# Feature pairs numbered around a circle in a DLRM tower: three pair tiles, seven load slots, one dot step per tile, a later second layer

## The chip, the cores and the metric

The kernel runs on one core of one Trainium2 chip. The core has a matrix engine (PE, with its weight loads shown apart as PEld), a vector engine (DVE), a scalar engine (ACT), GpSimd (POOL) and SyncE (SP), and sixteen DMA engines that the queues of SP, ACT and POOL share. The metric is device microseconds (us) of one execution. Beside the runs that are timed, one execution was recorded by the hardware profiler; all rows below come from that one.

## What is computed

A batch of 512 samples, each with 27 embedding rows of 128 values, gathered from 27 tables by index. For each sample all 351 dot products of two different embeddings are formed. The 27 x 128 embedding values, the 351 dots and 16 dense features go through three layers:

```python
e = jnp.stack([tbl_0[ids[:, 0]], ..., tbl_26[ids[:, 26]]], axis=1)     # 512 x 27 x 128
interactions = jnp.einsum('bfd,bgd->bfg', e, e)
flat_interactions = interactions[:, _TRIU_I, _TRIU_J]                  # 351 pairs
h = jnp.concatenate([e.reshape(B, -1), flat_interactions, dense_ctx], axis=1)
h = jnp.maximum(h @ W_top1 + b_top1, 0.0)                              # 3823 -> 512
h = jnp.maximum(h @ W_top2 + b_top2, 0.0)                              # 512 -> 256
y = h @ W_top3                                                         # 256 -> 1
```

All data is fp32. A product of layer 1 or 2 is made of three matmuls in a fast format: both operands are split in a high and a low part, and high x high, high x low and low x high are summed.

## The kernel before

The batch is cut into four tiles `t` of 128 samples, and the 27 features into nine groups of three (`GF`), so there are 36 steps `n` in an order written by hand (`SEQ`): tiles 0 and 1 interleaved at first, then tile 2, then tile 3. Eight groups of each tile are gathered by POOL, three indirect DMAs per group (L277), into six row slots; the ninth group (`GX`) is looked up by PE out of tables loaded in chunks ("t" chunks), in the first steps (L481).

Each engine runs its own list; semaphores tie them. In step `n` PE transposes the gathered rows of group `n` (L469), then sums the three features of group `n-1` into layer 1 (`sum_feature`, L491, nine matmuls of 128x512). ACT copies the transposed group twice: into `emb_sm`, sample by sample (L293), and as the high part `emb_hi` (L298); DVE makes the low part `emb_lo` (L368).

Weights come through `w_raw`, a ring of `W_SLOTS` = 5 slots of 256 KB, in the order of `SPLITS`; SP issues load `n` when DVE has finished load `n - 5` (L224); ACT makes `w_hi` (L306) and DVE `w_lo` (L373). There are 39 such loads: six table chunks, 27 embedding blocks, four blocks of pair rows (`w_rest`), two of layer 2.

What follows the last group of a tile is placed by `after(n, k)`, k steps behind it:

- k = 1 and 2: PE makes the dots of a tile in two halves (`interact`, L522), 64 small matmuls each, which the profile records as 128 instructions and 128 weight loads. DVE copies each half to `dots` (`copy_dots`, L392).
- SP then stores `dots` to DRAM in four column blocks (`store_dots`, L208) and reads them back transposed, pair by pair, into `z` (`load_block`, L215). A z tile has 128 rows of pairs; `BLOCKS` cuts the 27 x 27 square into four rectangles, so there are NZ = 4 z tiles with some pairs unused. SP does this in order, and the same queue carries the 16 dense rows (L247).
- k = 5: DVE splits z into high and low, two tiles at a time (`split_z`, L403 and L405). k = 6: PE sums the z tiles into layer 1 (`sum_pairs_and_dense`), three matmuls each, and ACT applies relu (`finish_h1`, L320).
- k = 7: PE transposes the result (L544), ACT and DVE split it (L327, L415). k = 8: PE runs layer 2 (`second_layer`, L555, 12 matmuls); k = 9: DVE finishes (L425, L427).

For tile 3 these steps come behind the loop, in the last trip. `HELD` = 11 features are held back from the loop: one is summed before the first half of the last dots, three between the halves, seven behind them while the dots travel to DRAM and back. There ACT issues half of the stores and loads. Layer 2 of tile 2 falls at n = 34, before the last group is transposed, and its PE work waits for DVE's `h1t_lo` (L551).

Of the kernel before, what the change touches and what calls it, by code (L numbers as in the profile page):

```python
# [4 lines left out]
P = 128  # L5
B, F, D = 512, 27, 128
NDENSE = 16
# [6 lines left out]
W_SLOTS = 5  # L14
# [21 lines left out]
HELD = 11  # L36
FIRST_HALF = 1
BETWEEN = 3
BLOCKS = ((0, 11), (11, 18), (18, 23), (23, 27))
NZ = len(BLOCKS)  # L40
AUX = 1 + NDENSE
ROW0 = (0, 0, 0, AUX)
# [13 lines left out]
for n_ in range((NA - 3) // 2):  # L56
    more = (("w", 3 + 2 * n_), ("w", 4 + 2 * n_)) + ((("t", 3 + n_ // 2),) if n_ in (0, 2, 4) else ())
# [4 lines left out]
assert all(e * (e - a) + r <= P for (a, e), r in zip(BLOCKS, ROW0))  # L62
# [19 lines left out]
def build(nc, ids, ids_t, tables, w1_emb, w1_rest, w2, b2, w3, dense_t, scratch, out):  # L82
# [4 lines left out]
    with ctx:  # L87
# [57 lines left out]
        z_zeroed = sem("z_zeroed")  # L145
# [11 lines left out]
        dots_stored = [sem(f"dots_stored{r}") for r in range(NZ)]  # L157
        dense_loaded = sem("dense_loaded")
        z_loaded = [sem(f"z_loaded{h}") for h in range(2)]
# [46 lines left out]
        def store_dots(queue, r):  # L206
            a, e = BLOCKS[r]
            queue.dma_start(scratch[r], dots[:, a:e, :].rearrange("p g i -> p (g i)")).then_inc(dots_stored[r], 16)  # L208

        def load_block(queue, r):  # L210

            a, e = BLOCKS[r]
            pairs, w = e * (e - a), (e - a) * QUAD
            src = bass.AP(tensor=scratch[r].tensor, offset=0, ap=[[QUAD, pairs], [QUAD * w, 4], [1, QUAD]])
            queue.dma_start(z[ROW0[r]:ROW0[r] + pairs, r, :].rearrange("p (j i) -> p j i", j=4),  # L215
                            src).then_inc(z_loaded[r // 2], 16)

        @block.sync
        def _(sp):
# [23 lines left out]
            sp.wait_ge(z_zeroed, 2)  # L243
            for t in range(T):
                if t > 0:
                    sp.wait_ge(z_ready, 2 * t)
                sp.dma_start(z[1:AUX, NZ - 1, :], dense_t[:, t * P:(t + 1) * P]).then_inc(dense_loaded, 16)  # L247
                sp.wait_ge(dots_copied, 2 * (t + 1))
                if t > 0:
                    for h in range(2):  # L250
                        sp.wait_ge(z_loaded[h], 32 * t)
                mine = range(NZ) if t < T - 1 else (0, 2)
                for r in mine:
                    store_dots(nc.sync, r)
                for r in mine:
                    sp.wait_ge(dots_stored[r], 16 * (t + 1))
                    load_block(nc.sync, r)
# [25 lines left out]
        def _(act):  # L283
# [28 lines left out]
            def finish_h1(t):  # L312
                act.wait_ge(h1_done, 2 * (t + 1))
# [31 lines left out]
            for h in range(2):  # L345
                act.wait_ge(z_loaded[h], 32 * (T - 1))
            store_dots(nc.scalar, 1)
            store_dots(nc.scalar, 3)
            act.wait_ge(z_ready, 2 * (T - 1))
            for r in (1, 3):  # L350
                act.wait_ge(dots_stored[r], 16 * T)
                load_block(nc.scalar, r)
# [6 lines left out]
        def _(dve):  # L359
            nc.vector.memset(z[:], 0.0).then_inc(z_zeroed, 1)  # L360
            dve.wait_ge(z_zeroed, 1)
            nc.vector.memset(z[0:1, NZ - 1, :], 1.0).then_inc(z_zeroed, 1)
# [23 lines left out]
            def copy_dots(t):  # L386
                if t > 0:
                    for r in range(NZ):
                        dve.wait_ge(dots_stored[r], 16 * t)
# [6 lines left out]
            def split_z(t, h):  # L396
                dve.wait_ge(z_loaded[h], 32 * (t + 1))
                if h == 1:
                    dve.wait_ge(dense_loaded, 16 * (t + 1))
                if t > 0:  # L400
                    dve.wait_ge(h1_done, 2 * t)
                v = slice(2 * h, 2 * h + 2)
# [261 lines left out]
```

## Time and profile before

| | us |
|---|---|
| median of 3 runs | 159.31 (158.86 to 159.49) |
| the profiled execution, its own time | 157.72 |
| its span in the profile | 155.8 |
| PE busy | 139.2 (89% of the span) |
| PE weight loads busy | 108.6 (70%) |
| POOL busy | 95.4 (61%) |
| DVE busy | 78.0 (50%) |
| ACT busy | 61.8 (40%) |
| mean DMA rate | 127 GB/s |

The busy time of an engine is the time in which it has an instruction in flight. PE's matmuls overlap, so its 89% does not mean that it works at its peak; where it stands still is read from the idle times of the timeline. In 40 slices of the span PE's row is at 9 from a fifth of the span to nine tenths of it, with a thin beginning and a thin end. POOL's row is at 7 or 8 until four fifths, then 0. The granted clock of PE is full in all slices but one.

### The profile page before, as it was taken

To read this page: it belongs to the slowest core of one execution; us is meant where nothing else is said; L and a number is where in the kernel's file an instruction comes from. 1 tells how busy PE (TensorE), PEld (TensorE's weight loads), DVE (VectorE), ACT (ScalarE), POOL (GpSimd) and SP (SyncE) were. 2 spreads that over 40 slices of the span, in tenths; PEclk is the share of its full clock that TensorE was granted. 3 is DMA by queue.
4 is the path that set the end of the run, shared out by engine and by line. 5 is a ranking of instruction groups with operands and counts; after the bars stand their busy time and mean duration, and the time that the engine had idled before them with its cause. 6 is when DMAs were issued, how large, how long until landed. Compare 5 with 4: busy or idle time off the path is not lost.

```text
span 155.8 us, 3824 instructions
## 1 busy us (share of the span) xinstructions
PE 139.2 (89%) x1609; PEld 108.6 (70%) x1609; DVE 78.0 (50%) x148; ACT 61.8 (40%) x132; POOL 95.4 (61%) x103
## 2 busy tenths in 40 slices
PE   2699569998999999899999999999999995999672
PEld 1476347766888876688877888898778884878351
DVE  4999499889567856445114434133133324320312
ACT  3453356664597844542320332344104407200030
POOL 3777777777778877777777777777777740000000
PEclk9999968999999999999999999999999999999999
DMA  4855787768578885362112652121125610004300
GB/s 106 289 117 174 246 273 194 250 197 260 176 218 266 265 266 173 98 163 71 53 55 55 181 99 53 56 60 53 55 55 149 132 53 0 4 4 126 52 4 1
DMA packets 19911, 19.86 MB, mean 127 GB/s; under 512 B 10735, under 2 KB 13619, under 8 KB 19894
## 3 DMA queue, kind: packets, MB, share of 16 engines
q1 hardware_dynamic: 15566, 13.01, 28.1%
q0 software_dynamic: 3072, 6.30, 14.8%
q10 hardware_dynamic: 1256, 0.31, 0.9%
q8 instruction: 13, 0.21, 0.5%
q14 instruction: 4, 0.03, 0.1%
HBM read 17.83 MB, written 1.77 MB: 126 GB/s over the span
## 4 chain that ended last, share of the span: by engine, by line
PE 77%; DVE 9%; DMA 7%; ACT 4%; issue 2%; ACTq 0%; DVEq 0%
PE h_ps L491 48%; PE dot_ps L522 8%; PE dot_ps L481 7%; PE tr_ps L469 6%; PE h_ps L555 4%; DVE w_lo L373 3%; DMA w_raw<-tbl_dram 3%; DMA z<-scratch_dram 2%; DVE w_hi L383 2%; DMA scratch_dram<-dots 2%; DVE emb_lo L368 1%; ACT emb_sm L293 1%; DMA looked_up<-ids_t_dram 1%; PE h_ps L487 1%; ACT emb_hi L298 1%
## 5 line engine op out<-in xcount | busy, mean ns | idle before, releaser
L277 POOL DMA_INDIRECT rows<-tbl_dram,idx x96 | 94.6, 985 | 30.7 <-issue 28.4
L491 PE MATMUL h_ps<-w_hi,emb_hi 128*128 128x512 f32 x108 | 44.9, 416 | 0.3 <-DVE w_lo L373 0.3
L491 PE MATMUL h_ps<-w_hi,emb_lo 128*128 128x512 f32 x108 | 42.6, 395 | 0.0
L491 PE MATMUL h_ps<-w_lo,emb_hi 128*128 128x512 f32 x108 | 42.3, 392 | 0.0
L368 DVE TENSOR_TENSOR emb_lo<-tr_ps,emb_hi 128x384 fp32r<-128x384 f32 x32 | 17.8, 556 | 44.9 <-ACT emb_hi L298 44.8
L293 ACT ACTIVATE emb_sm<-tr_ps 128x384 f32<-128x384 f32 x32 | 17.9, 559 | 48.6 <-PE tr_ps L469 48.6
L373 DVE TENSOR_TENSOR w_lo<-w_raw,w_hi 128x512 fp32r<-128x512 f32 x39 | 25.4, 690 | 2.2 <-ACT w_hi L306 2.2
L306 ACT ACTIVATE w_hi<-w_raw 128x512 fp32r<-128x512 f32 x39 | 22.8, 632 | 8.1 <-DMA w_raw<-tbl_dram 5.3
L491 PEld LDWEIGHTS h_ps<-w_hi,emb_lo 128*128 128x128 f32 x108 | 20.3, 188 | 5.0 <-issue 0.4
L491 PEld LDWEIGHTS h_ps<-w_hi,emb_hi 128*128 128x128 f32 x108 | 20.3, 188 | 4.1 <-DVE emb_lo L368 0.7
L491 PEld LDWEIGHTS h_ps<-w_lo,emb_hi 128*128 128x128 f32 x108 | 20.4, 189 | 3.4
L469 PE MATMUL tr_ps<-ident,rows 128*128 128x128 f32 x96 | 16.3, 280 | 0.0
L298 ACT ACTIVATE emb_hi<-tr_ps 128x384 fp32r<-128x384 f32 x32 | 15.4, 482 | 0.0
L522 PEld LDWEIGHTS dot_ps<-emb_sm 128*32 128x32 f32 x1024 | 11.2, 109 | 5.5 <-issue 4.5
L469 PEld LDWEIGHTS tr_ps<-ident,rows 128*128 128x128 f32 x96 | 12.2, 143 | 3.6 <-issue 0.5
L522 PE MATMUL dot_ps<-emb_sm 128*32 128x27 f32 x1024 | 13.5, 195 | 1.2 <-issue 0.7
L320 ACT ACTIVATE w_raw<-h_ps 128x256 f32<-128x256 f32 x8 | 2.6, 381 | 26.4 <-PE h_ps L491 26.4
L481 PE MATMUL dot_ps<-w_hi 128*128 128x512 f32 x12 | 6.6, 617 | 4.8 <-DVE w_hi L383 4.8
L392 DVE COPY dots<-dot_ps 128x432 f32<-128x432 f32 x8 | 4.8, 602 | 8.9 <-PE dot_ps L522 8.9
L383 DVE TENSOR_SCALAR w_hi<-h_ps,table_row 128x512 fp32r<-128x512 f32 x12 | 8.3, 744 | 1.0 <-PE h_ps L487 1.0
L481 PEld LDWEIGHTS dot_ps<-w_hi 128*128 128x128 f32 x12 | 3.1, 266 | 7.8 <-DVE w_hi L383 7.3
L383 DVE TENSOR_SCALAR w_lo<-h_ps,table_row 128x512 fp32r<-128x512 f32 x12 | 8.3, 739 | 0.0
(53 smaller groups left out, 105.4 us busy)
## 6 DMA issues: line engine op xcount, KB each, us to landing
w_raw<-w_emb_dram SPq DMA_DIRECT2D x27, 256.0 KB, 3.0
w_raw<-tbl_dram SPq DMA_DIRECT2D x6, 256.0 KB, 3.5
rows<-tbl_dram,idx POOLq DMA_INDIRECT x96, 2.7
w_raw<-w_rest_dram SPq DMA_DIRECT2D x4, 256.0 KB, 3.0
scratch_dram<-dots SPq DMA_DIRECT2D x4, 176.0 KB, 2.6
w_raw<-w_dram SPq DMA_DIRECT2D x2, 256.0 KB, 3.8
scratch_dram<-dots SPq DMA_DIRECT2D x3, 112.0 KB, 2.8
scratch_dram<-dots SPq DMA_DIRECT2D x4, 80.0 KB, 2.5
```

Of the source, the lines that this page charges most:

```text
L277: nc.gpsimd.indirect_dma_start(out=rows[:, i % ROW_SLOTS, c, :], out_offset=None, in_=tables[f][:, :], in_offset=bass.IndirectOffsetOnAxis ...
L293: nc.scalar.activation(dst, values(n).rearrange("p f b -> p b f"), ACT.Copy).then_inc(emb_sm_ready, 1)
L298: nc.scalar.activation(emb_hi[:, n % SPLIT_SLOTS, :, :], values(n), ACT.Copy).then_inc(hi_ready, 1)
L306: nc.scalar.activation(split_home(i, w_hi), raw_home(i), ACT.Copy).then_inc(w_hi_ready, 1)
L368: nc.vector.tensor_tensor(emb_lo[:, n % SPLIT_SLOTS, :, :], values(n), emb_hi[:, n % SPLIT_SLOTS, :, :].bitcast(fp32), ALU.subtract).then_ ...
L373: nc.vector.tensor_tensor(split_home(i, w_lo), raw_home(i), split_home(i, w_hi).bitcast(fp32), ALU.subtract).then_inc(w_lo_ready, 1)
L383: nc.vector.tensor_scalar(out=ones(q), in0=id_ps[c][:], scalar1=table_row[:, k:k + 1], scalar2=None, op0=ALU.is_equal).then_inc(ones_built, 1)
L469: last = nc.tensor.transpose(tr_ps[i % TR_BANKS][:, c * P:(c + 1) * P], rows[:, i % ROW_SLOTS, c, :], ident[:])
L481: mm = nc.tensor.matmul(look_ps[c][:], (w_lo if low else w_hi)[:, W0 + half, v], ones(q), start=k == 0 and not low, stop=k == VC - 1 and low)
L491: return nc.tensor.matmul(h1_ps[t % 2][:], lo if m == 2 else hi, (w_lo if m == 1 else w_hi)[:, w, :], start=start and m == 0, stop=stop an ...
L522: last = nc.tensor.matmul(dot_ps[h][QUAD * j:QUAD * (j + 1), i * F:(i + 1) * F], emb_sm[:, t % SM_SLOTS, b:b + QUAD], emb_sm[:, t % SM_SLO ...
L555: return nc.tensor.matmul(h2_ps[:, 0:H2], (h1t_lo if m == 2 else h1t_hi)[:, c, :], (w_lo if m == 1 else w_hi)[:, NW + c // 2, v], start=c ...
```

## The change

1. Pairs are numbered around a circle: feature f is paired with f+1, ..., f+13 (mod 27). 27 x 13 = 351, so each pair comes once, and nine features fill 117 of the 128 rows of a z tile: three z tiles (NZ = 3) instead of four. The 11 spare rows of two of them take the dense features and the bias row. There is one weight block less (`w_rest` 3 instead of 4), so 38 loads. 
2. `dots` is stored in two halves of 64 partitions, each by two DMAs: all 27 columns, and columns 0 to 12 once more behind them, so that f+k needs no wrap. The loads are 12 per tile, one per z tile and quarter of the samples, each of 117 pieces of 128 bytes. In the last trip SP has one half and ACT the other.
3. `W_SLOTS` goes from 5 to 7.
4. `interact` runs both halves of a tile in one step (k = 1) and `copy_dots` at k = 1.
5. `split_z` works tile by tile; `h1_done` counts once per tile.
6. Layer 2 of tile 2 and its finish leave the loop: PE does it behind the last dots, and `HELD` is 10, so that six features follow it. DVE's `finish(2)` stands between `copy_dots(3)` and `split_z(3)`.
7. z is set to one once, where it was zeroed and one row set.

```diff
-W_SLOTS = 5
+W_SLOTS = 7
-HELD = 11
+HELD = 10
-BLOCKS = ((0, 11), (11, 18), (18, 23), (23, 27))
+KD = (F - 1) // 2
+NZ = 3
+FR = F // NZ
+PAIRS = FR * KD
...
+        def store_dots(queue, q):
+            v = slice(q * P // 2, (q + 1) * P // 2)
+            queue.dma_start(scratch[v, 0:F * QUAD], dots[v, :, :]...).then_inc(dots_stored[q], 16)
+            queue.dma_start(scratch[v, F * QUAD:], dots[v, 0:KD, :]...).then_inc(dots_stored[q], 16)
+        def load_pairs(queue, r, j):
+            w = (F + KD) * QUAD
+            src = bass.AP(tensor=scratch.tensor, offset=(j * QUAD + r * FR) * w + (r * FR + 1) * QUAD,
+                          ap=[[w + QUAD, FR], [QUAD, KD], [1, QUAD]])
+            queue.dma_start(z[0:PAIRS, r, j * QUAD:(j + 1) * QUAD], src).then_inc(z_loaded[r], 16)
...
-                mine = range(NZ) if t < T - 1 else (0, 2)
+                mine = range(2) if t < T - 1 else range(1)
+                for q in mine:
+                    store_dots(nc.sync, q)
+                for q in mine:
+                    sp.wait_ge(dots_stored[q], 32 * (t + 1))
+                for r in range(NZ):
+                    for q in mine:
+                        load_pairs(nc.sync, r, 2 * q)
+                        load_pairs(nc.sync, r, 2 * q + 1)
...
-                if after(n, 2) is not None:
-                    copy_dots(after(n, 2))
+                if after(n, 1) is not None:
+                    copy_dots(after(n, 1))
...
-                for h in range(2):
-                    if after(n, 1 + h) is not None:
...
+                    for h in range(2):
+                        interact(after(n, 1), h)
...
-                if after(n, 8) is not None:
+                if after(n, 8) in range(T - 2):
                     second_layer(after(n, 8))
...
             interact(T - 1, 1)
+            second_layer(T - 2)
```

On PE, from the second layer of tile 2 to the first half of the last dots, the list before reads (L555 is layer 2, L469 the transposes of the last gathered group, L491 one held feature, L522 the dots):

```order
L555 MATMUL h_ps<-w_hi,h1t_hi 128x256
L555 MATMUL h_ps<-w_lo,h1t_hi 128x256
L555 MATMUL h_ps<-w_hi,h1t_lo 128x256 x4
L469 MATMUL tr_ps<-ident,rows 128x128 x3
L491 MATMUL h_ps<-w_hi,emb_hi 128x512
L491 MATMUL h_ps<-w_lo,emb_hi 128x512
L491 MATMUL h_ps<-w_hi,emb_lo 128x512
L522 MATMUL dot_ps<-emb_sm 32x27 x64
```

The same place after the change (L549 are the transposes of the layer-1 result of tile 2, which stood ahead of layer 2 before; L475, L497 and L528 are the L469, L491 and L522 of before):

```order
L549 MATMUL h_ps<-ident,w_raw 128x128 x4
L475 MATMUL tr_ps<-ident,rows 128x128 x3
L497 MATMUL h_ps<-w_hi,emb_hi 128x512
L497 MATMUL h_ps<-w_lo,emb_hi 128x512
L497 MATMUL h_ps<-w_hi,emb_lo 128x512
L528 MATMUL dot_ps<-emb_sm 32x27 x64
```

The twelve matmuls of layer 2 left this place and stand behind the second half of the dots, ahead of the last six features; one feature more stands ahead of L549.

On SP's queue, the round trip of one tile before (dense rows, four stores, four loads):

```order
L247 DMA z<-dense_t_dram 16x128
L208 DMA scratch_dram<-dots 128x352
L208 DMA scratch_dram<-dots 128x224
L208 DMA scratch_dram<-dots 128x160
L208 DMA scratch_dram<-dots 128x128
L215 DMA z<-scratch_dram 121x4x32
L215 DMA z<-scratch_dram 126x4x32
L215 DMA z<-scratch_dram 115x4x32
L215 DMA z<-scratch_dram 108x4x32
```

and after:

```order
L253 DMA z<-dense_t_dram 10x128
L253 DMA z<-dense_t_dram 6x128
L213 DMA scratch_dram<-dots 64x864
L214 DMA scratch_dram<-dots 64x416
L213 DMA scratch_dram<-dots 64x864
L214 DMA scratch_dram<-dots 64x416
L221 DMA z<-scratch_dram 117x1x32 x12
```

The nine issues of a tile became eighteen, all on the same queue; in the last trip SP and ACT have six of the loads each.

## Rows read from the trace of the kernel before

**Rows 1.** The chain of work that ended last: share of the span by engine.
```profile
PE 77%; DVE 9%; DMA 7%; ACT 4%; issue 2%; ACTq 0%; DVEq 0%
```
**Rows 2.** Windows: stretch, length, busy us (count) of PE, PEld, DVE, ACT, POOL; clock, DMA, GB/s.
```profile
75.00:100.00 25.00, 24.80 (x368) 20.34 (x367) 7.33 (x17) 7.69 (x20) 18.90 (x21) 1.00 0.32 82
125.00:145.00 20.00, 17.86 (x331) 14.24 (x329) 4.97 (x12) 3.97 (x10) 1.48 (x2) 1.00 0.16 42
```
**Rows 3.** Timeline of POOL: start, length, line, what, idle before and why.
```profile
49.08 1.42 POOL L277 DMA_INDIRECT rows<-tbl_dram,idx  x1 [0.30 <-issue]
...
118.34 0.95 POOL L277 DMA_INDIRECT rows<-tbl_dram,idx  x1 [0.30 <-issue]
...
125.85 0.94 POOL L277 DMA_INDIRECT rows<-tbl_dram,idx  x1 [0.31 <-issue]
```
**Rows 4.** Landing of the gathers issued at 46.5-50.5, then at 115.8-119.3.
```profile
DMA to landing us min/median/max: 3.2/3.8/4.3
...
DMA to landing us min/median/max: 2.7/3.4/3.6
```
**Rows 5.** Timeline of PE: the transposes of gathered groups 11, 29 and 31.
```profile
53.86 0.49 PE L469 MATMUL tr_ps<-ident,rows 128*128 128x128 f32 x3
...
123.40 0.49 PE L469 MATMUL tr_ps<-ident,rows 128*128 128x128 f32 x3
...
133.43 0.49 PE L469 MATMUL tr_ps<-ident,rows 128*128 128x128 f32 x3
```
**Rows 6.** Timeline of the first 25 us: DVE, SP's queue, PE.
```profile
9.52 0.68 DVE L373 TENSOR_TENSOR w_lo<-w_raw,w_hi 128x512 fp32r<-128x512 f32 x1
...
14.84 0.33 SPq L237 DMA_DIRECT2D w_raw<-tbl_dram  x1
...
20.88 0.71 PE L481 MATMUL dot_ps<-w_hi 128*128 128x512 f32 x1 [3.28 <-DVE w_hi L383]
```
**Rows 7.** Timeline of the dots: tile 0's second half, then tile 2's first half.
```profile
63.41 0.26 PE L522 MATMUL dot_ps<-emb_sm 128*32 128x27 f32 x7 [0.67 <-issue]
...
109.94 1.37 PEld L522 LDWEIGHTS dot_ps<-emb_sm 128*32 128x32 f32 x123 [0.36 <-issue]
109.94 1.82 PE L522 MATMUL dot_ps<-emb_sm 128*32 128x27 f32 x128
```
**Rows 8.** Chain in order of time (start, length, what): three features and tile 2's four z tiles.
```profile
123.89 4.88 PE h_ps L491 x21
```
**Rows 9.** Timeline from the layer-1 result of tile 2 to the last dots.
```profile
129.63 0.60 PE L544 MATMUL h_ps<-ident,w_raw 128*128 128x128 f32 x4
...
130.33 0.66 ACT L327 ACTIVATE h1t_hi<-h_ps 128x256 fp32r<-128x256 f32 x2
130.87 0.64 ACT L293 ACTIVATE emb_sm<-looked_up 128x384 f32<-128x384 f32 x1
...
131.40 0.52 ACT L298 ACTIVATE emb_hi<-looked_up 128x384 fp32r<-128x384 f32 x1
...
131.90 0.38 PE L555 MATMUL h_ps<-w_hi,h1t_hi 128*128 128x256 f32 x1 [1.67 <-DVE h1t_lo L415]
...
134.56 1.29 PE L522 MATMUL dot_ps<-emb_sm 128*32 128x27 f32 x128
```
**Rows 10.** Chain in order of time: a small load at the start, then the last trip.
```profile
0.75 1.50 DMA looked_up<-ids_t_dram
...
139.56 0.62 DVE dots L392
...
140.20 2.73 DMA scratch_dram<-dots
...
143.40 3.49 DMA z<-scratch_dram
...
147.72 1.66 PE h_ps L491 x6
```
**Rows 11.** Tile z: SP's load issues, ns min/median/max, first and last start.
```profile
L215 SPq DMA_DIRECT2D z<-scratch_dram x14: 251/378/781, 67.1 to 143.3; - x14
```

More of the change, by code:

```diff
@@ L55 @@
 TURNS = ((0, AT_START),)
-for n_ in range((NA - 3) // 2):
-    more = (("w", 3 + 2 * n_), ("w", 4 + 2 * n_)) + ((("t", 3 + n_ // 2),) if n_ in (0, 2, 4) else ())
+for n_ in range((NA - 2) // 2):
+    more = tuple(("w", k) for k in range(3 + 2 * n_, min(5 + 2 * n_, NA))) + ((("t", 3 + n_ // 2),) if n_ in (0, 2, 4) else ())
     SPLITS += more
@@ L156, in build @@
         dots_copied = sem("dots_copied")
-        dots_stored = [sem(f"dots_stored{r}") for r in range(NZ)]
+        dots_stored = [sem(f"dots_stored{q}") for q in range(2)]
         dense_loaded = sem("dense_loaded")
-        z_loaded = [sem(f"z_loaded{h}") for h in range(2)]
+        z_loaded = [sem(f"z_loaded{r}") for r in range(NZ)]
         z_hi_ready = sem("z_hi_ready")
@@ L344, in _ @@
             act.wait_ge(dots_copied, 2 * T)
-            for h in range(2):
-                act.wait_ge(z_loaded[h], 32 * (T - 1))
+            for r in range(NZ):
+                act.wait_ge(z_loaded[r], 64 * (T - 1))
             store_dots(nc.scalar, 1)
[L348 to L352, printed above, removed]
+            act.wait_ge(z_ready, NZ * (T - 1))
+            act.wait_ge(dots_stored[1], 32 * T)
+            for r in range(NZ):
+                load_pairs(nc.scalar, r, 2)
+                load_pairs(nc.scalar, r, 3)
             finish_h1(T - 1)
@@ L387, in copy_dots @@
                 if t > 0:
-                    for r in range(NZ):
-                        dve.wait_ge(dots_stored[r], 16 * t)
+                    for q in range(2):
+                        dve.wait_ge(dots_stored[q], 32 * t)
                 for h in range(2):
@@ L529, in sum_pairs_and_dense @@
                     pe.wait_ge(w_lo_ready, DONE["w", NW - 1])
-                for h in range(2):
-                    pe.wait_ge(z_ready, 2 * t + h + 1)
-                    for r in (2 * h, 2 * h + 1):
-                        for m in range(3):
-                            last = product(t, m, z_hi[:, r, :], z_lo[:, r, :], F + r, False, r == NZ - 1)
-                    last.then_inc(h1_done, 1)
+                for r in range(NZ):
+                    pe.wait_ge(z_ready, NZ * t + r + 1)
+                    for m in range(3):
+                        last = product(t, m, z_hi[:, r, :], z_lo[:, r, :], F + r, False, r == NZ - 1)
+                last.then_inc(h1_done, 1)
             def transpose_h1(t):
@@ L595, in _ @@
                     summed = k + 1
-                for h in range(2):
-                    if after(n, 1 + h) is not None:
-                        if n == LAST[0] + 1:
-                            pe.wait_ge(pads_ready, 1)
-                        interact(after(n, 1 + h), h)
+                if after(n, 1) is not None:
+                    if n == LAST[0] + 1:
+                        pe.wait_ge(pads_ready, 1)
+                    for h in range(2):
+                        interact(after(n, 1), h)
                 if after(n, 6) is not None:
@@ L639 @@
     rest = np.full((NZ, P), -1)
-    for r, (a, e) in enumerate(BLOCKS):
-        rest[r, ROW0[r]:ROW0[r] + e * (e - a)] = pair_row[:e, a:e].reshape(-1)
-    rest[NZ - 1, 1:AUX] = pairs + np.arange(NDENSE)
-    rest[NZ - 1, 0] = pairs + NDENSE
+    f, k = np.arange(F)[:, None], np.arange(1, KD + 1)[None, :]
+    rest[:, :PAIRS] = pair_row[np.minimum(f, (f + k) % F), np.maximum(f, (f + k) % F)].reshape(NZ, PAIRS)
+    for r, row, first, many in DENSE:
+        rest[r, row:row + many] = pairs + first + np.arange(many)
+    rest[NZ - 1, PAIRS] = pairs + NDENSE
     below = np.concatenate([w1[emb_rows:], np.asarray(inputs["b_top1"])[None, :], np.zeros((1, H1), w1.dtype)])
@@ L656 @@
         dram("dense_t_dram", np.asarray(inputs["dense_ctx"]).T),
[L657 to L658 removed]
+        nc.dram_tensor("scratch_dram", (P, (F + KD) * QUAD), mybir.dt.float32, kind="Internal").ap(),
     ]
```

71 lines of the change are left out of this document (27 added, 44 removed).

## The prediction

> **What bounds the kernel now.** I read the chain of waits first: 77% of the span is PE's [rows 1]. Then the stretches: between 75 and 100 us PE is busy 24.80 of 25 us at full clock, POOL 18.90 of 25 [rows 2]. So the middle is PE's list from end to end, and an instruction less there is its time less, as long as nothing else is next in line. The thin ends are other matters. At the start PE stands 3.28 us for a one-hot row that DVE builds late [rows 6]; in the last trip it waits for layer 2's operands [rows 9] and for the round trip of the dots through DRAM [rows 10].
>
> What is next in line is POOL. Its gathers run one after the other, 0.94 us and 0.30 us of issue, and none waits for PE [rows 3]: this chain won't move when PE gets faster. So I ask how early PE could take each group. Group 11's last gather is issued at 49.08 and lands 3.2 to 4.3 us later, so at 52.9 by the middle value; PE takes it at 53.86: about 1.0 us to spare [rows 3 to 5]. Group 29: 118.34 plus 2.7 (the least, as for most gathers late in the run) is 121.0, taken at 123.40: 2.4 us. Group 31, the last: 125.85 + 2.7 = 128.5, taken at 133.43: 4.9 us. These margins are **caps**: PE may run ahead of its old schedule by 1.0 us at group 11, by 2.4 us at group 29, by 4.9 us at group 31.
>
> **The change part by part.** I add up how far PE is ahead of its old schedule, and cut the sum at each cap.
>
> *Seven slots.* The fourth table chunk is load 8. With five slots it waits for the low part of load 3 and is issued at 14.84; with seven it waits for load 1, which DVE did at 9.52 + 0.68 = 10.2 [rows 6]. That is 4.6 us earlier, and DVE's one-hot rows, and PE's 3.28 us of standing, hang behind it. DVE has six low parts in between, so I count 1 to 3 us of the front won. The cap at group 11 leaves 1.0 of it. I take **0.9**, bounds 0.3 and 1.5 (the early loads run beside the gathers, where the 1.42 us of one shows that these are touched [rows 3]). The dropped weight block takes one load, one ACT and one DVE instruction from the same stretch, inside this cap.
>
> *One z tile less.* 21 matmuls take 4.88 us [rows 8], 0.232 each; three fewer per tile are 0.70. Tiles 0 and 1 are summed ahead of group 29: **1.4**. Tile 2 behind it: **0.7**. Tile 3's is in the tail, below.
>
> *Dots in one step.* A half of tile 2's dots takes 1.82 us, and PE's weight loads stand 0.36 us before it [rows 7]. In one step that entry is paid once instead of twice: +0.36 in each of three tiles, +1.1 at most. Against it: in one of eight halves PE stood 0.67 us with no wait of its own ("issue") [rows 7], and 256 matmuls with as many weight loads back to back may starve more often: up to two such stalls per tile, 3 x (0.36 - 1.34) = -2.9. Bounds +1.1 and -2.9; one stall in each step is near the row, 3 x (0.36 - 0.67) = -0.9, and one was there already: I take **0**. The gain would fall to the cap anyway. The Trainium skill, "Runtime: NRT & Kernel Launch", section "Instruction fetch mechanics", says that instructions come in 16 KiB blocks of 256 and that crossing a block is mostly hidden; by it this term would be +1.1, which the cap cuts to 0.1, and by the stall in the row it is below zero.
>
> The earlier dots also make the z tiles of tiles 0 to 2 earlier by some 2.4 us or more (one group of PE's work), which pays for the longer queue on SP (third rival).
>
> Ahead at group 29: 0.9 + 1.4 + 0 = 2.3, just inside the cap of 2.4. After tile 2's sum: **3.0**.
>
> *Layer 2 of tile 2.* Before, PE waited 1.67 us for it, worked until 133.43 (1.53 us), then transposed the last group and began the last dots at 134.56 [rows 5, 9]. Both leave, and one feature (0.70) comes in ahead: PE alone would win 2.5 us. But the dots need the last group's `emb_sm` from ACT, and ACT's list is in order: it first splits the layer-1 result of tile 2. Before: PE's transposes at 129.63, ACT at 130.33, next 130.87, next 131.40 [rows 9]; the last `emb_sm` could follow some 0.4 behind that and take 0.6, so the dots begin at 132.4. With the feature more, 133.1. The gain is 134.56 - 133.1 = **1.45**, and PE then stands about 1 us for ACT. With 3.0 ahead the dots begin at about 130.1; the last gather's floor is 128.5 + (134.56 - 133.43) = 129.6, so it just holds.
>
> *The last trip.* Between first and second half nothing changes. Behind the second half PE has layer 2 (1.5) and six features (4.2), 5.7 us where it had seven features and then stood. The path is the round trip. Before: stores at 140.20, last load landed at 143.40 + 3.49 = 146.89, DVE 0.83 until 147.72, PE 1.66 for six matmuls [rows 10]: 9.2 us in all. After: all stores must land ahead of any load. The second stores had landed by 143.36, 3.2 us after issue; there are 1280 columns to store instead of 864, so 3.2 to 4.7; I take 3.5, since most of a store is latency. Then six loads per queue, five issues ahead of the last at 0.38 each [rows 11]: 1.9 (bounds 1.25 and 3.9). Its landing: 1.5 us for a small load, 3.49 for the last one of before [rows 10]; 15 KB are near the first, I take 1.8. DVE one z tile instead of two: 0.4 to 0.83, taken 0.6. PE three matmuls less: 1.66 - 0.70 = 0.96. Sum 8.8: a gain of **0.4**, bounds -0.9 and +1.1. The first z tile is split some 7 us after the dots, so PE's 5.7 us are covered. The Trainium skill, "DMA: Bandwidth & Descriptors", section "Why a DMA increments its semaphore by 16 and not by 1", says that a DMA is spread over the largest number of engines, 16 at most, that divides the outer sizes of both its sides; for 9 x 13 pieces against 117 rows that is 9. By it the loads have 9/16 of the engines, and the tail's gain would be nearer its lower bound. No row here shows how many engines a load uses.
>
> **How the numbers follow.** 2.3 + 0.7 + 1.45 + 0.4 = 4.85 us off the profiled execution's own 157.72 (155.8 of span and 1.9 around it): 152.9. The median of the runs shown, 159.31, stands 1.59 above that execution; I add it: **154.4**. About 0.5% (0.8 us) is what a measurement of this kernel can tell from no change.
>
> **The rivals.**
> - *POOL's chain gets later.* More weight traffic at the start delays the gathers, and every cap falls. Of the rows, the 1.42 us gather and landings of 3.8 instead of 2.7 stand for it; that the last weight loads end earlier stands against. One us later: 155.4. Chance 0.15.
> - *The dots starve on instructions*, two stalls of 0.67 per step: -2.9, so 157.3. For it: the one stall in the row; against: seven of eight halves without. Chance 0.13.
> - *The loads' issue decides, and it is slower than before.* SP issues 12 loads per tile. In tile 2 the dots begin at 109.94, end 3.6 later, are copied and stored by about 118, and the third z tile is wanted behind three features and two z tiles, at 123.89 + 15 x 0.232 = 127.4 [rows 8]; less 2.4 us for landing and DVE, some 7 us are left, 0.58 per load. The median issue was 0.38, the longest 0.78 [rows 11]. At 0.78 each of three tiles stops PE for 12 x 0.2 = 2.4 us, and the tail loses 5 x 0.4 = 2.0: -9.2 + 4.85, so 163.7. It turns slower from 0.67 per load on: 5 x 0.29 + 36 x 0.09 is the whole gain. Against: the long issues stood behind three big loads each. Chance 0.09.
> - *More than forecast*: gathers earlier since the weight loads end sooner, the last dots at POOL's floor, tail at +1.1: 153.0 to 153.4. Chance 0.05.
> - *No change* that can be told: the front gives nothing, the dots starve, the tail loses. Chance 0.06.
>
> The forecast itself (153.5 to 155.4) has 0.52. Faster by over 0.5%: 0.52 + 0.15 + 0.13 + 0.05 = 0.85; within 0.5%: 0.06; slower: 0.09. The range goes from 152.9 (best caps and tail) to 157.4 (front 0.3, one more stall in each step, tail -0.8; it takes in the starving case).
>
> **What would show it.** Group 11's transposes at 53.0 and group 29's near 121.1, with PE standing for gathers there now and then; the last group's transposes just behind its landing at 128.5; ACT's `emb_sm` as what releases the last dots at about 130; PE standing a us ahead of the first z tile in the last trip; load issues of 0.33 to 0.4. Wrong it would be if PE stood for z in the middle, if "issue" ahead of dots went over 2 us in all, or if gathers ended later than 126.8.

## The result, and the profile after

The changed kernel takes 181.75 us (median of 4 runs, 178.69 to 182.95) where the kernel before, on the same chip, takes 159.09: the ratio is 1.131, interval 1.116 to 1.146. (This ratio and those below are taken over undisturbed runs, so they differ a little from the quotients of the medians.) The forecast was 154.4, faster. It was wrong in sign: the change costs 13%. The profiled execution below took 180.62 us, of which 178.7 are span.

The page of the changed kernel: span, busy time by engine, the granted clock in 40 slices, the chain that ended last by engine, and three groups (line, engine, operation, count | busy us, mean ns | idle before, and what ended it):

```profile
span 178.7 us, 3841 instructions
PE 146.8 (82%) x1597; PEld 111.9 (63%) x1597; DVE 78.0 (44%) x154; ACT 61.4 (34%) x131; POOL 96.0 (54%) x103
PEclk9999999999999999985999997899699996999755
PE 29%; POOL 19%; SPq 17%; DMA 16%; issue 11%; DVE 3%; ACTq 3%; ACT 1%; DVEq 0%
L528 PE MATMUL dot_ps<-emb_sm 128*32 128x27 f32 x1024 | 12.9, 197 | 5.4 <-issue 4.1
L497 PE MATMUL h_ps<-w_hi,z_hi 128*128 128x512 f32 x12 | 6.4, 531 | 13.4 <-DVE z_lo L412 13.4
L410 DVE CAST z_hi<-z 128x128 fp32r<-128x128 f32 x12 | 3.1, 257 | 25.5 <-DMA z<-scratch_dram 25.5
```

Before, 77% of the chain was PE's [rows 1]; now it is 29%, and SP's queue, which did not appear there, has 17%. PE stands 178.7 - 146.8 = 31.9 us, where before it stood 155.8 - 139.2 = 16.6 (page of before). The largest single cause is its wait for z, 13.4 us in the second of the three groups above; before, the same wait was this (us in total, times, longest):

```profile
PE h_ps L491 <- DVE z_lo L405: 1.5, 2, 1.4
```

PE is also busy 7.6 us longer with 12 matmuls fewer. The clock row gives the reason: it falls in five places from 76 us on, and before it fell only near the start (in two slices, to 6 and 8 tenths).

The loads of z by their issues (ns min/median/max, first and last start), to be read against [rows 11]:

```profile
L221 SPq DMA_DIRECT2D z<-scratch_dram x42: 737/737/871, 68.0 to 165.5; - x42
L221 ACTq DMA_DIRECT2D z<-scratch_dram x6: 760/764/871, 161.8 to 165.9; - x6
```

In [rows 11] the median was 378 and the longest 781. Here the shortest is 737.

The chain in order of time (start, length, what) through tile 0's trip, then the last trip:

```profile
58.20 1.01 issue
...
62.08 0.53 SPq L213
62.65 0.59 SPq L214
...
63.92 3.95 DMA scratch_dram<-dots
67.95 0.87 SPq L221
...
75.91 0.74 SPq L221
76.69 2.41 DMA z<-scratch_dram
79.12 0.24 DVE z_hi L410
79.39 0.30 DVE z_lo L412
79.73 1.65 PE h_ps L497 x3
...
82.02 3.72 PE h_ps L497 x9
...
158.03 3.72 DMA scratch_dram<-dots
161.82 0.87 ACTq L221
...
165.13 0.77 ACTq L221
165.93 2.31 DMA z<-scratch_dram
...
168.87 1.66 PE h_ps L497 x3
...
172.28 2.94 PE h_ps L560 x12
```

Between the first and the last row of L221 on SP's queue stand nine more like them, one every 0.78 us; the twelfth is issued inside the 2.41 us that the chain gives to the DMA. So twelve issues take 9.5 us, and PE's sum waits for the last of them. Tiles 1 and 2 read the same, from 96.81 and from 134.01 on.

PE's timeline around that place (start, length of the group, line, what, idle before and why):

```profile
59.21 1.59 PE L528 MATMUL dot_ps<-emb_sm 128*32 128x27 f32 x123 [1.01 <-issue]
...
76.49 0.50 PE L497 MATMUL h_ps<-w_hi,z_hi 128*128 128x512 f32 x1 [2.06 <-DVE z_lo L412]
...
79.73 0.80 PE L497 MATMUL h_ps<-w_hi,z_hi 128*128 128x512 f32 x1 [2.29 <-DVE z_lo L412]
...
84.81 0.63 PE L497 MATMUL h_ps<-w_lo,emb_hi 128*128 128x512 f32 x1
```

The bracket is what PE waited for: z, twice in this tile. The last row is an ordinary matmul of a feature; in the 75 to 100 us of [rows 2] one like it takes 0.39. Here it takes 0.63, because the clock that PE is granted has fallen. Windows of the changed kernel (stretch, length, busy us and count of PE, PEld, DVE, ACT, POOL; clock, DMA share, GB/s):

```profile
75.00:100.00 25.00, 19.60 (x326) 15.71 (x327) 6.68 (x16) 4.83 (x12) 18.90 (x20) 0.86 0.32 85
...
78.60:85.50 6.90, 5.77 (x15) 4.33 (x15) 1.54 (x4) 1.55 (x4) 5.10 (x6) 0.51 0.18 49
...
170.50:178.70 8.20, 4.62 (x19) 3.43 (x18) 1.61 (x5) 1.67 (x5) 0.00 (x0) 0.50 0.01 2
```

Where PE was busy 24.80 of 25 us at clock 1.00 [rows 2], it is busy 19.60 at 0.86. Clock 0.5 is the lower of the two levels, 1.2 GHz. There are five such stretches, and ahead of each PE stood: for z (from 74.4 to 79.7, 106.5 to 108.6, 141.4 to 145.4 and 162.5 to 167.2, with little work in between) or in the dots (124.3 to 126.0). Not every stand is followed by one: behind the 1.38 us in tile 1's dots (until 89.9) the clock row stays at 9.

### The profile page after: what moved, and what is told of

The parts are those of the page before. It is cut to its first block, busy times and chain, and to the rows that moved or that the text cites. A ratio compares the mean times of both kernels' runs of the same rounds, so it can differ in the third digit from the quotient of the medians.

```text
span 178.7 us, 3841 instructions
## 1 busy us (share of the span) xinstructions
PE 146.8 (82%) x1597; PEld 111.9 (63%) x1597; DVE 78.0 (44%) x154; ACT 61.4 (34%) x131; POOL 96.0 (54%) x103
## 4 chain that ended last, share of the span: by engine, by line
PE 29%; POOL 19%; SPq 17%; DMA 16%; issue 11%; DVE 3%; ACTq 3%; ACT 1%; DVEq 0%
POOL rows L287 19%; PE h_ps L497 16%; SPq L221 14%; DMA scratch_dram<-dots 8%; PE dot_ps L528 7%; DMA z<-scratch_dram 5%; PE h_ps L560 2%; ACTq L221 2%; SPq L213 2%; PE tr_ps L475 2%; DMA rows<-tbl_dram,idx 2%; DVE dots L400 1%; DMA idx<-ids_dram 1%; SPq L214 1%; PE h_ps L549 1%
## 5 line engine op out<-in xcount | busy, mean ns | idle before, releaser
L497 PE MATMUL h_ps<-w_hi,emb_hi 128*128 128x512 f32 x108 | 47.1, 436 | 0.0
L497 PE MATMUL h_ps<-w_hi,emb_lo 128*128 128x512 f32 x108 | 44.4, 411 | 0.8 <-issue 0.8
L497 PE MATMUL h_ps<-w_lo,emb_hi 128*128 128x512 f32 x108 | 44.1, 409 | 0.0
L497 PEld LDWEIGHTS h_ps<-w_hi,emb_lo 128*128 128x128 f32 x108 | 21.4, 198 | 6.2 <-issue 1.2
L497 PEld LDWEIGHTS h_ps<-w_hi,emb_hi 128*128 128x128 f32 x108 | 21.8, 202 | 4.1 <-issue 0.4
L497 PEld LDWEIGHTS h_ps<-w_lo,emb_hi 128*128 128x128 f32 x108 | 21.7, 201 | 3.7
L475 PE MATMUL tr_ps<-ident,rows 128*128 128x128 f32 x96 | 17.4, 294 | 2.0 <-DMA rows<-tbl_dram,idx 2.0
L528 PE MATMUL dot_ps<-emb_sm 128*32 128x27 f32 x1024 | 12.9, 197 | 5.4 <-issue 4.1
L497 PE MATMUL h_ps<-w_hi,z_hi 128*128 128x512 f32 x12 | 6.4, 531 | 13.4 <-DVE z_lo L412 13.4
L475 PEld LDWEIGHTS tr_ps<-ident,rows 128*128 128x128 f32 x96 | 12.8, 150 | 6.7 <-DMA rows<-tbl_dram,idx 3.2
L528 PEld LDWEIGHTS dot_ps<-emb_sm 128*32 128x32 f32 x1024 | 11.1, 111 | 8.8 <-issue 6.9
L410 DVE CAST z_hi<-z 128x128 fp32r<-128x128 f32 x12 | 3.1, 257 | 25.5 <-DMA z<-scratch_dram 25.5
L497 PEld LDWEIGHTS h_ps<-w_hi,z_hi 128*128 128x128 f32 x12 | 2.4, 204 | 17.5 <-DVE z_lo L412 17.1
```

Of the source, the lines that this page charges most:

```text
L475: last = nc.tensor.transpose(tr_ps[i % TR_BANKS][:, c * P:(c + 1) * P], rows[:, i % ROW_SLOTS, c, :], ident[:])
L497: return nc.tensor.matmul(h1_ps[t % 2][:], lo if m == 2 else hi, (w_lo if m == 1 else w_hi)[:, w, :], start=start and m == 0, stop=stop an ...
L528: last = nc.tensor.matmul(dot_ps[h][QUAD * j:QUAD * (j + 1), i * F:(i + 1) * F], emb_sm[:, t % SM_SLOTS, b:b + QUAD], emb_sm[:, t % SM_SLO ...
```

## The price of a load

**One question first:** is an issue of 0.74 us the price of this pattern, or of the place in the kernel where it stands? The kernel `probe_shapes` leaves the changed kernel's list of operations as it is and gives the loads of tiles 0 to 2 other source patterns, four loads of each. Output rows are then other data than the reference's.

```diff
+SHAPES = ((None, (KD, FR, 1, 41), (PAIRS,)),
+          ((112,), (8, 14, 41, 1), (16, 7, 40, 1)),
+          ((3, 39, 40, 1), (39, 3, 4, 1), (64,)),
+          (None, None, None))
...
+                levels = [[kind[2] * QUAD, kind[0]], [kind[3] * QUAD, kind[1]]] if len(kind) > 1 else [[QUAD, kind[0]]]
+                src = bass.AP(tensor=scratch.tensor, offset=j * QUAD * w, ap=levels + [[1, QUAD]])
```

> The changed kernel with other read patterns in tiles 0 to 2 (the values read there are not the pairs; the last tile is read as in the changed kernel). Each z tile of a tile has four loads of one pattern. Tile 0: 9x13 as changed, 13x9 with the short strides outside, 117 rows in one uniform run. Tile 1: 112 uniform rows, 8x14, 16x7. Tile 2: 3x39, 39x3, 64 uniform rows. All are single loads of 128-byte pieces on SP's queue. Theory 'two source levels cost the issue': the three uniform patterns issue in 0.33 to 0.40 us, all two-level ones in 0.65 to 0.80. Rival 'it is the number of loads one after the other, whatever the pattern': every pattern issues in 0.65 to 0.80. Second rival 'an outer count that is not a power of two costs': 8x14, 16x7, 64 and 112 (16 x 7) at 0.33 to 0.40, 9x13, 13x9, 3x39 and 39x3 at 0.65 to 0.80. The time of the whole says little here.

It took 179.57 us. Its issues on SP's queue (ns min/median/max): first 9 x 13 pieces as in the change, then 112 pieces at one step, then two steps of three and 39, then 64 pieces at one step:

```profile
L231 SPq DMA_DIRECT2D z<-scratch_dram x4: 737/750/875, 70.4 to 72.9; - x4
...
L231 SPq DMA_DIRECT2D z<-scratch_dram x4: 326/420/424, 98.8 to 100.1; - x4
...
L231 SPq DMA_DIRECT2D z<-scratch_dram x4: 686/728/812, 135.1 to 137.5; - x4
...
L231 SPq DMA_DIRECT2D z<-scratch_dram x4: 538/594/597, 141.6 to 143.5; - x4
```

The other patterns, from the same trace, one by one: 117 pieces at one step 367 to 379 ns (the first, behind slower ones, 549); 13 x 9: 772; 8 x 14: 655 to 729; 16 x 7: 592 to 683; 39 x 3: 782 to 844. All of them move pieces of 128 bytes, between 112 and 117 of them but for the 64. So the pattern decides, not the place: rows that lie at two different steps cost about twice what as many at one step cost. Two steps that multiply to 112, with a power of two on one side, are only somewhat cheaper (0.59 to 0.73). And fewer rows are not cheaper either: 64 cost more than 112. Both rivals fall, the number of loads and the power of two; the theory's own bounds were missed by the 64 (dearer) and in part by 16 x 7 (cheaper). The half-tile stores of the change point the same way. They are 64 rows each, 0.50 to 0.61 us on SP's queue, where a store of 128 rows had a median of 0.44 in the kernel before; but their rows are also longer (864 and 416 columns against 128 to 352).

The Trainium skill, "Perfetto Trace Analysis", section "What "DMA-bound" means", says that a solid row of DMA bars on the issuing engine shows descriptors being made, not data moving. The trace agrees: the twelve bars stand 0.04 us apart, and while they are issued the DMA engines are busy 0.29 of the time in tile 0 (67.95 to 77.43) and 0.10 in tile 2 (134.01 to 143.46). No row here shows what happens inside such a bar. The remedy that the page names in its section "DMA Optimizations", more issuing engines, was not tried in the middle trips.

**The change with cheap loads.** `a_flat_reads` alters one thing in the changed kernel: each load reads 117 consecutive pieces instead of the pairs, so z holds other numbers. Count, bytes, order and waits stay.

```diff
-            src = bass.AP(tensor=scratch.tensor, offset=(j * QUAD + r * FR) * w + (r * FR + 1) * QUAD,
-                          ap=[[w + QUAD, FR], [QUAD, KD], [1, QUAD]])
+            src = bass.AP(tensor=scratch.tensor, offset=j * QUAD * w,
+                          ap=[[QUAD, PAIRS], [1, QUAD]])
```

> The changed kernel, but each load reads 117 uniform rows of the scratch (the wrong pairs), same number of loads, pieces and bytes. Theory 'two source levels cost the issue': loads issue in 0.33 to 0.40 us, PE's wait for z falls from 13.4 us to under 2 in the middle tiles, the granted clock stays at full through the middle, and the time falls from 181.75 to 156 to 162. Rival 'number of loads': issues stay at 0.74, time 179 to 184.

162.71 us (161.19 to 163.45), ratio 1.029, interval 1.017 to 1.040: the pattern alone is worth 181.75 - 162.71 = 19.0 us by the medians, and (1.131 - 1.029) x 159 = 16 by the two ratios. Busy times, the load's issues, and two of PE's waits (us in total, times, longest):

```profile
PE 138.4 (86%) x1597; PEld 107.4 (67%) x1597; DVE 77.9 (49%) x154; ACT 61.1 (38%) x131; POOL 95.1 (59%) x103
...
L221 SPq DMA_DIRECT2D z<-scratch_dram x42: 303/378/618, 68.4 to 148.7; - x42
...
PE dot_ps L528 <- issue: 3.8, 4, 1.4
...
PE h_ps L497 <- DVE z_lo L412: 2.8, 2, 2.1
```

PE waits 2.8 us for z instead of 13.4, and is busy 138.4 instead of 146.8. So of the 18.5 us between the two spans 10.1 are PE standing less and 8.4 are the same matmuls at the higher clock. But this is still 3.8 us slower than the kernel before on the same chip (158.92), and the "issue" in front of the dots is all there.

## The dots in one step

**Undone beside the slow loads.** `a_dots_split` is the changed kernel with its own loads, the dots of tiles 0 to 2 and their copy back at their old places, in two steps.

```diff
-                if after(n, 1) is not None:
-                    copy_dots(after(n, 1))
+                if after(n, 2) is not None:
+                    copy_dots(after(n, 2))
...
-                    for h in range(2):
-                        interact(after(n, 1), h)
+                for h in range(2):
+                    if after(n, 1 + h) is not None:
...
+                        interact(after(n, 1 + h), h)
```

> The changed kernel with its own two-level loads, only the dots of tiles 0 to 2 back in two steps. Theory (the twelve loads of 0.74 us and the half clock behind the standing of PE are the loss; the one step buys back a lead for them): the stalls with no releaser, 4.1 us, go, but the dots end about a feature's work later while the loads still take 8.9 us a tile, so PE stands for z by some 2 us more in each of three tiles: z wait 18 to 22 us instead of 13.4, time 180 to 188. Rival (the stalls inside the one step, and the lower clock that follows them, are most of the loss): 168 to 175, z wait about as before.

187.23 us (186.15 to 188.95), ratio 1.176, interval 1.161 to 1.190. PE's largest wait:

```profile
PE h_ps L497 <- DVE z_lo L412: 19.9, 10, 3.2
```

No "issue" in front of the dots is left, and the kernel is 5.5 us slower by the medians (about 7 by the ratios), as the theory said: the wait for z grew from 13.4 to 19.9, and without the last trip from 9.5 to 16.8. The rival, by which the stalls were most of the loss, falls. Beside loads of 9.5 us a tile the one step is a help, since it starts them earlier.

**Undone beside cheap loads.** `a_flat_dots_split` makes the same edit in `a_flat_reads`.

> As the kernel with uniform reads (the wrong pairs), but with the dots of a tile in two steps again, and their copy one step later. Theory 'dots in one step run out of instructions': the idle 'issue' time ahead of dots falls from some 4 us to under 1.5 in all, and the time is 1.5 to 4 us under that of uniform reads alone. Rival 'the stalls come from the traffic of the loads': within 0.8 us of it.

162.53 us (161.20 to 165.71), ratio 1.028, interval 1.013 to 1.042: no difference from `a_flat_reads` that can be told, and the gain that I expected did not come. The same wait:

```profile
PE h_ps L497 <- DVE z_lo L412: 7.2, 9, 2.1
```

The 3.8 us of stalls left and 4.4 us of waiting for z came in their place (7.2 against 2.8). Twelve issues of 0.38 us, with what lies between them, are 5 us a tile, and that is still too many when the dots end one group later.

**In the kernel before.** `b_dots_one` makes the opposite edit in the kernel before: its four cheap loads, the dots in one step.

```diff
-                if after(n, 2) is not None:
-                    copy_dots(after(n, 2))
+                if after(n, 1) is not None:
+                    copy_dots(after(n, 1))
...
-                for h in range(2):
-                    if after(n, 1 + h) is not None:
...
+                if after(n, 1) is not None:
...
+                    for h in range(2):
+                        interact(after(n, 1), h)
```

> The kernel before, with nothing but the dots of a tile in one step and their copy one step earlier. Theory 'dots in one step run out of instructions': PE stands 1.0 to 1.7 us once in each of the three steps, right after an instruction block of 16384 bytes was fetched; against it 0.36 saved three times and 0.67 that stood there before: 160 to 162 us. Rival 'the step as such is free, the stalls of the changed kernel come with its loads': 157.5 to 159.

165.01 us (164.65 to 165.96) beside 158.92, ratio 1.045, interval 1.036 to 1.054: one step alone costs 6.1 us by the medians (about 7 by the ratio), more than I had expected of it. PE's timeline behind tile 0's dots:

```profile
60.56 1.48 PE L522 MATMUL dot_ps<-emb_sm 128*32 128x27 f32 x123 [0.75 <-issue]
...
66.59 0.79 PE L491 MATMUL h_ps<-w_hi,emb_lo 128*128 128x512 f32 x1 [3.61 <-issue]
67.19 0.63 PE L491 MATMUL h_ps<-w_hi,emb_hi 128*128 128x512 f32 x1
```

PE stands in the dots, then 3.61 us between two matmuls of a feature, for nothing that the profile shows, and works at the lower clock until 69.5 (0.63 a matmul). In the other two tiles it stands 1.6 and 0.8 us in the dots.

**What PE stands for.** If one counts PE's matmuls, weight loads and semaphore instructions in the order of their records, these stalls come at fixed counts: 706, 961, 1473 and 2242 in the changed kernel, in `a_flat_reads` and in `b_dots_one`; the differences are 255, 512 and 769. Each of them ends 1.2 to 1.6 us behind the end of a packet of 16 KiB in the queue that the page calls "instruction" (13 packets, 0.21 MB). In `b_dots_one` PE's weight loads stand 4.0 us ahead of 66.59, and that packet only began 1.6 us into the gap. If it is the count that matters and not the dots, other instructions ahead must shift the place. `a_flat_shift` puts 50 idle transposes, 100 records, at the start of `a_flat_reads`:

```diff
+            for i in range(50):
+                nc.tensor.transpose(tr_ps[2][:, 0:P], ident[:], ident[:])
```

> The kernel with uniform reads (a_flat_reads, the wrong pairs, dots in one step), with 50 idle transposes of the identity put ahead of PE's first group: 100 records more on PE. Theory 'PE stands at the ends of instruction blocks': the stalls in and behind the dot steps, at records 706, 961, 1473 and 2242 of PE's list, come at the same counts from the start (within 3), that is 100 records earlier in the work: in the middle of a step instead of two thirds down, and the feature that stood at 961 is replaced by a dot. Rival 'the dots stand for something of their own': the stalls stay at the same place of the work, at 806, 1061, 1573 and 2342. Both expect some 2 to 3 us more at the start, and 161 to 166 in all.

162.07 us. The stalls did not travel with the dots (that would have been 806, 1061, 1573, 2342). Nor did they come at the same four counts again, as the theory expected: 961 alone did. They stand at 961, 1730, 2497 and 3266, 767 to 769 apart, which is three times 256. All counts of both lists leave 193 or 194 when divided by 256, so they are places on one grid. PE's timeline:

```profile
64.15 0.59 PE L528 MATMUL dot_ps<-emb_sm 128*32 128x27 f32 x44 [1.60 <-issue]
...
86.78 0.38 PE L549 MATMUL h_ps<-ident,w_raw 128*128 128x128 f32 x2 [1.19 <-issue]
```

One of them now falls on the transposes of a layer-1 result, one on layer 2 (at 144.8), ahead of which nothing was changed but the count. So the count of instructions says where a stall can stand. Why only four of the thirteen places on this grid show one in the changed kernel is not settled. With the dots in two steps (`a_dots_split`, `a_flat_dots_split`) none does, so 512 records of dots in one stretch bring them out; that short instructions are then used up faster than they come in is likely, and no run tests it. The Trainium skill, "Runtime: NRT & Kernel Launch", section "Instruction fetch mechanics", which the prediction had weighed, says blocks of 256 instructions in 16 KiB, crossings mostly hidden. The counts agree with the blocks, and nine of thirteen crossings do pass unseen; the other four cost PE 0.8 to 1.7 us each in the changed kernel, and one cost 3.6 in `b_dots_one`.

## The rest of the change

`a_flat_quads_split` has the dots in two steps and three cheap loads per tile (all four quarters in one, as before; 117 consecutive pieces of each, so z holds other numbers). What is left of the change is three z tiles, seven slots, and layer 2 of tile 2 behind the last dots.

```diff
+            src = bass.AP(tensor=scratch.tensor, offset=j * QUAD * w,
+                          ap=[[QUAD, PAIRS], [QUAD * w, m], [1, QUAD]])
...
-                    for q in mine:
-                        load_pairs(nc.sync, r, 2 * q)
-                        load_pairs(nc.sync, r, 2 * q + 1)
+                    load_pairs(nc.sync, r, 0, 2 * len(mine))
```

> The changed kernel with uniform reads (the wrong pairs), all four quarters of a z tile in one load (three loads per tile, six in the last trip, 117 x 4 pieces, the form that the kernel before has), and the dots in two steps. What is left of the change then: one z tile less, seven slots, the later layer 2, half stores. If the rest of my sum holds (the loads and the one dot step were all that went wrong): PE doesn't stand for z in the middle, clock full, 154 to 156.5. Rival 'the front and the z tile are eaten by gathers that come later': 157 to 159, with PE standing for gathers around group 8 to 12 and nothing won there.

154.91 us (153.47 to 157.35) beside 159.31, ratio 0.970, interval 0.965 to 0.976. Its load issues, and two of PE's waits:

```profile
L222 SPq DMA_DIRECT2D z<-scratch_dram x12: 325/437/464, 70.8 to 142.8; - x12
...
PE tr_ps L473 <- DMA rows<-tbl_dram,idx: 3.8, 3, 1.7
...
PE h_ps L495 <- DVE z_lo L410: 2.0, 2, 1.6
```

A load of 468 pieces is issued in 0.44 us, less than the change's 117 pieces. Its source has two steps as well, but only one of them leads from row to row; the other leads from quarter to quarter inside a row of z. So two steps by themselves are not what is dear: it was dear wherever the rows lay at two. PE now waits 3.8 us for gathers, the next in line that the prediction had named, and 2.0 for z. This version is no kernel to use, since its z isn't made of the circle's pairs.

**The slots.** `a_fqs_five` is the same with five slots; both were run a second time side by side as `a_fqs_seven2` and `a_fqs_five2`.

```diff
-W_SLOTS = 7
+W_SLOTS = 5
```

> As a_flat_quads_split, but with five load slots instead of seven. Theory 'seven slots win 0.9 us at group 11, as far as the gathers let them': 0.5 to 1.2 us slower than with seven. Rival 'the early loads delay the gathers by as much as PE wins': within 0.4 us, the transposes of group 11 at the same time within 0.3 us, and the gathers of groups 3 to 10 landing earlier than with seven.

> Seven slots again (three uniform loads per tile, dots in two steps), beside the same kernel with five on the same chip, for a closer interval: the forecast's term says 0.9 us faster than five slots, the rival (the gathers are next in line, and come later) 0 to 0.3. Time 154 to 156.

> Five slots again, the partner of the seven: by the forecast's term 0.9 us slower than seven, by the rival 0 to 0.3. Time 154 to 156.5.

Medians: seven slots 154.91 and 154.58, five slots 155.14 and 155.28. Over all twelve runs of each the means are 154.82 and 155.55 with standard deviations of 1.26 and 1.03, so seven are 0.7 us faster, give or take 0.9. Over those runs alone that the ratios take (nine and eleven) the means are 154.28 and 155.37: 1.1 us, give or take 0.8. The term of 0.9 is inside both; nothing is inside the first only. So a gain near the forecast is likely, and not quite sure. In the second pair, PE's wait for gathers with seven slots (us in total, times, longest):

```profile
PE tr_ps L473 <- DMA rows<-tbl_dram,idx: 1.3, 1, 1.3
```

And with five slots, where no such wait is listed, PE's largest wait:

```profile
PE dot_ps L485 <- DVE w_hi L389: 4.3, 2, 4.1
```

With seven PE arrives earlier and stands for a gather (1.3 us here, 3.8 in the first run); with five it stands 4.1 us at once in front for a one-hot row, and for no gather. In the first pair, counted from the first gather, seven slots take group 11 at 50.53 instead of 51.43 us, 0.9 earlier, and group 12 at 56.59 instead of 55.71, because its rows landed 1.65 us later. In the second pair group 12 comes 0.4 earlier. The granted clock parts the two more clearly than the times: with five slots its mean was 0.967 to 0.978 in all twelve runs, with seven it was 0.989 to 1.0 in nine of twelve. Between 15 and 32 us it was 0.80 in both traces with five slots, behind the stand for the one-hot row; with seven it was 1.00 in the first trace and 0.80 in the second. The prediction's term has nothing of this.

**Layer 2 alone.** `b_layer2_late` is the kernel before with layer 2 of tile 2 and its finish moved behind the last dots, nothing else.

```diff
-HELD = 11
+HELD = 10
...
-                if after(n, 9) is not None:
+                if after(n, 9) in range(T - 2):
...
+            finish(T - 2)
...
-                if after(n, 8) is not None:
+                if after(n, 8) in range(T - 2):
...
+            second_layer(T - 2)
```

> The kernel before with one part of the change: layer 2 of tile 2 and its finish behind the last dots, ten features held. My term of 1.45 us: the last dots begin 1.2 to 1.7 us earlier, released by ACT's emb_sm, PE stands about 1 us ahead of them, and the time falls by 1.0 to 1.7 us (157.2 to 157.9 against 158.9). Rival 'the round trip of the last dots doesn't follow': within 0.4 us of the kernel before.

157.63 us (median of 12 runs, 156.82 to 160.71) beside 159.31, ratio 0.990, interval 0.986 to 0.994. It leaves nothing out and beats both kernels. PE and ACT ahead of the last dots, which answers [rows 9]:

```profile
131.76 0.60 PE L545 MATMUL h_ps<-ident,w_raw 128*128 128x128 f32 x4
...
133.00 0.65 ACT L293 ACTIVATE emb_sm<-looked_up 128x384 f32<-128x384 f32 x1
...
133.94 0.56 ACT L293 ACTIVATE emb_sm<-tr_ps 128x384 f32<-128x384 f32 x1
...
134.55 1.29 PE L523 MATMUL dot_ps<-emb_sm 128*32 128x27 f32 x128 [1.16 <-ACT emb_sm L293]
```

The dots wait 1.16 us for ACT's `emb_sm`, as the prediction had it ("about 1 us"). From the transposes of tile 2's layer-1 result to the dots it is now 134.55 - 131.76 = 2.79 us, where before it was 134.56 - 129.63 = 4.93 [rows 9]; less the one feature that moved ahead of the transposes (0.70), that is 1.44 us won. The dots of this execution still begin no earlier than before, against what I had expected of its trace: PE came to the transposes 2.1 us later, of which 0.70 are that feature; ahead of it PE had stood 1.6 us for nothing that the profile shows, near 60 and 65 us, before 0.7.

## Why the prediction was wrong

**The step that failed is the price of a load.** The prediction took 0.38 us, the median of [rows 11], and held against the third rival that "the long issues stood behind three big loads each". That was read from a row in which every load had its rows at one step; none of [rows 11] shows the pattern of the change. In its place stand 0.74 us, worth 19.0 of the 22.7 us by which the medians differ (16 of 21 by the ratios). The rival's mechanism is what happened, and its turning point, 0.67 per load, was passed. Its chance of 0.09 was far too small: for an operation whose pattern no row shows, the longest row, 0.78, was as likely a price as the median.

**The rival's time, 163.7, was too good by 18 us**, for three reasons that the rows show (their shares were not parted):

- *The room ahead of the loads.* It allowed 8 us from the start of tile 2's dots until they are stored. In the trace it is 122.22 to 134.01, 11.8 us: the dots with their stall take 5.1, the copy 0.6, and the stores 6. The prediction said for the last trip that all stores must land ahead of any load, and did not carry that into the other three.
- *The clock.* A standing PE was counted as its own length. The rows show more: ahead of every stretch at 1.2 GHz PE had stood, and nine matmuls then take 3.72 us (82.02 in the chain) where [rows 8] price 2.09. Of the span that cheap loads give back, 8.4 us are this.
- *The last trip.* Forecast 8.8 us from the first store's issue to the end of the sum, measured 157.46 to 170.53, 13.1: stores 4.3 instead of 3.5, five issues ahead of the last load 4.1 instead of 1.9, landing 2.31 instead of 1.8, and three matmuls 1.66 instead of 0.96 at the lower clock. DVE's 0.6 held. A gain of 0.4 became a loss of 3.9, beyond the bound of -0.9.

**The dots in one step** were taken at 0 with bounds of +1.1 and -2.9. By themselves they cost 6.1 us in the kernel before and gain 5.5 us beside the slow loads. The sign of this part depends on another, and the prediction costed them apart. Its one sentence on the dots' earlier end gave 2.4 us a tile and left it out of the sum; that size held (16.8 - 9.5 = 7.3 us of waiting for z in three tiles), but it did not "pay for the longer queue": PE stood 9.5 us for z in those tiles all the same. The stall in [rows 7] was one of a kind that comes with the count of instructions, 1.0 to 1.7 us in each step of the changed kernel. In the kernel before it stands at count 961 too, and so is of that kind; the other halves cross such places as well and pass, and the rows of the prediction could not tell that a whole step would not.

**What held.** Layer 2 of tile 2: forecast 1.45, measured 159.31 - 157.63 = 1.7 (0.9 to 2.2 by the interval), with the wait for ACT where it was foreseen. The rest of the change together: forecast 154.4, and without the failed step and the one step 154.91. That these lie so near is partly luck: `a_flat_quads_split` has other loads than the change, and its parts are not those of the sum. The cap by the gathers was seen: PE stands for them as soon as it runs ahead. Seven slots: 0.9 forecast, 0.7 or 1.1 measured with 0.9 or 0.8 either way, so likely and not confirmed. One z tile less was not run by itself. Two of the signs that the prediction had named for being wrong came at once in the changed kernel's trace: PE stood for z in the middle, and "issue" ahead of the dots was 4.1 us, over 2.

**The sums in sequence:** 181.75; loads at one step 162.71 (-19.0); three loads instead of twelve and the dots in two steps 154.91 (-7.8). The two edits of the last step weren't parted in full: the dots alone gave 0.2, which is inside the noise, and three loads with the dots in one step were not run. Open stays what inside an issue takes the time, and whether the circle could be read cheaply in another layout of the DRAM copy; neither was tried.

## What to carry to other kernels

Price a DMA by a row with the same pattern, not by one of the same size; where no row has it, take the longest of its kind as the likely value, multiply by the count on its queue, and set that beside the time between the store and the wait. Count a wait of the bottleneck engine nearly twice when its clock falls behind it, and look in the trace for what it paid at the lower level. Where two parts of a change meet on one queue, cost them together: here one step of dots gained 5.5 us beside slow loads and lost 6.1 in the kernel before, whose loads are cheap.

## What the runs showed of the hardware that was not expected

- A load of 117 pieces of 128 bytes is issued in 0.38 us when its rows lie at one step and in 0.74 when they lie at two (medians of `a_flat_reads` and the changed kernel); even 468 pieces, four in each row, cost only 0.44. Loads of 64 rows at one step cost 0.54 to 0.60, those of 112 rows 0.33 to 0.42.
- PE stands 0.8 to 1.7 us, once 3.6, at a few of the places that lie 256 records or a multiple apart; inserting 100 records ahead moves these stands to other instructions. With 512 records of dots in one stretch they came in every trace, with 256 seldom (0.7 us in the kernel before, 1.6 in `b_layer2_late`).
- Behind 1.7 to 5.3 us in which PE mostly stood, PE's granted clock was 0.5 for a stretch, though it then worked without a break (3.40 of 3.40 us from 146.9 on, at 0.50). Of the 18.5 us of span that the slow loads cost, 8.4 are work made longer and 10.1 the standing itself.
